# An attention and expert layer on eight cores: the first x halves issued by ScalarE, and a warm-up row of 16 matmuls

**Trace summary.** The page is one execution under the profiler, slowest core; times in us unless marked ns, Lnnn a source line. Parts: engine busy times, 40 slices in busy tenths (PEclk is TensorE's granted clock), DMA queues, the critical chain, the costliest instruction groups (busy, mean ns, idle before and its releaser), DMA issues.

```text
span 637.7 us, 8122 instructions; the slowest of 8 cores (629.1 to 637.7 us)
## 1 busy us (share of the span) xinstructions
PE 615.8 (97%) x3321; PEld 525.2 (82%) x3321; DVE 432.4 (68%) x464; ACT 317.5 (50%) x392; POOL 51.5 (8%) x38
## 2 busy tenths in 40 slices
PE   6999999999999997999999999998988999999997
PEld 4888889999999996899999978887766887788886
DVE  5746877596993675997579546655699984934331
ACT  5255358769765658576556243433665613321100
POOL 1000000000001000000000000000243401441000
PEclk9999999999999999899999999999999999999999
DMA  8999834616799995373251810013343037162511
GB/s 247 317 338 320 294 117 143 203 67 200 251 335 342 295 311 179 132 249 149 99 165 58 307 42 1 1 33 105 127 136 128 1 115 215 33 231 67 197 67 66
DMA packets 27110, 106.59 MB, mean 167 GB/s; under 512 B 3392, under 2 KB 3520, under 8 KB 23488
## 3 DMA queue, kind: packets, MB, share of 16 engines
q1 hardware_dynamic: 24192, 85.09, 40.9%
q10 hardware_dynamic: 2880, 20.97, 10.2%
HBM read 97.66 MB, written 8.39 MB: 166 GB/s over the span
## 4 chain that ended last, share of the span: by engine, by line
PE 78%; DVE 9%; DMA 8%; ACT 3%; issue 2%; SPq 0%; ACTq 0%; DVEq 0%
PE psum L748 25%; PE psum L749 25%; PE psum L750 25%; DMA ws<-kv_u 5%; DVE lo L979 3%; DMA rows<-x 2%; DVE p_lo L1153 1%; DVE zg_lo L1268 1%; DMA xs<-x_u 1%; DVE v_raw L1141 1%; DVE s_raw L1147 1%; ACT rows L571 1%; ACT hi L553 1%; ACT rows L568 1%; PE psum L946 1%
## 5 line engine op out<-in xcount | busy, mean ns | idle before, releaser
L748 PE MATMUL psum<-hi 128*128 128x256 f32 (+1 forms) x800 | 266.5, 333 | 8.3 <-DVE lo L979 4.7
L749 PE MATMUL psum<-lo,hi 128*128 128x256 f32 (+1 forms) x800 | 266.0, 333 | 0.0
L750 PE MATMUL psum<-hi,lo 128*128 128x256 f32 (+1 forms) x800 | 265.1, 331 | 0.0
L748 PEld LDWEIGHTS psum<-hi 128*128 128x128 f32 x800 | 153.0, 191 | 25.8 <-issue 5.3
L750 PEld LDWEIGHTS psum<-hi,lo 128*128 128x128 f32 x800 | 152.9, 191 | 14.6
L749 PEld LDWEIGHTS psum<-lo,hi 128*128 128x128 f32 x800 | 153.0, 191 | 14.3
L979 DVE TENSOR_TENSOR lo<-xs,hi 128x1024 fp32r<-128x1024 f32 x55 | 67.1, 1220 | 47.9 <-ACT hi L553 47.5
L553 ACT ACTIVATE hi<-xs 128x1024 fp32r<-128x1024 f32 x55 | 58.3, 1060 | 78.2 <-PE psum L750 72.8
L979 DVE TENSOR_TENSOR lo<-ws,hi 128x1024 fp32r<-128x1024 f32 x56 | 68.2, 1218 | 18.6 <-ACT hi L553 18.6
L553 ACT ACTIVATE hi<-ws 128x1024 fp32r<-128x1024 f32 x56 | 58.7, 1048 | 4.7 <-PE psum L750 2.9
L553 ACT ACTIVATE hi<-z_ring 128x1024 fp32r<-128x1024 f32 x32 | 33.0, 1050 | 33.6 <-PE psum L750 21.5
(11 more groups left out here) (183 smaller groups left out, 794.4 us busy)
## 6 DMA issues: line engine op xcount, KB each, us to landing
ws<-kv_u SPq DMA_DIRECT2D x48, 512.0 KB, 12.2
xs<-x_u SPq DMA_DIRECT2D x39, 512.0 KB, 12.2
rows<-x ACTq DMA_DIRECT2D x16, 1024.0 KB, 9.6
rows<-a_rows ACTq DMA_DIRECT2D x4, 1024.0 KB, 4.9
z_ring<-a_u SPq DMA_DIRECT2D x8, 512.0 KB, 3.3
z_ring<-x_u SPq DMA_DIRECT2D x8, 512.0 KB, 3.8
z_ring<-b_u SPq DMA_DIRECT2D x8, 512.0 KB, 3.7
res<-x SPq DMA_DIRECT2D x4, 1024.0 KB, 12.4
```

Of the source, the lines that this page charges most:

```text
L748: pe.matmul(target, sh, mh, start=first, stop=False, skip_group_check=shared)
L749: pe.matmul(target, sh, ml, start=False, stop=False, skip_group_check=shared)
L750: return pe.matmul(target, sl, mh, start=False, stop=last, skip_group_check=shared)
```

**Old kernel.**

| what | us |
|---|---|
| median of 3 runs (lowest, highest) | 640.88 (639.37, 669.95) |
| the profiled execution, time of the slowest core | 639.47 |
| its span on the slowest core, core 6 | 637.7 |
| spans of the eight cores | 629.1 to 637.7 |
| TensorE busy with matmuls, core 6 | 615.8 (97%) |
| VectorE, ScalarE busy | 432.4 (68%), 317.5 (50%) |
| chain that ended last | PE 78%, DVE 9%, DMA 8%, ACT 3% |

**Computes.**

```python
xn = layernorm(x)                                   # x: (2, 2048, 2048) f32
qkv = xn @ Wqkv + bqkv                              # three parts of 512 columns
attn = softmax(q @ k.T / sqrt(512))
a = (attn @ v) @ Wo + bo
scores = (xn @ Wq_w.T) @ keys.T                     # router, 64 experts, top 16
gate = softmax of the top 16, spread over the 64 experts
z = (xn @ A_w.T).reshape(.., 64, 8) * gate[..., None]
return x + a + 2.0 * (z.reshape(.., 512) @ B_w.T)
```

**Patch.** ScalarE, and no longer SyncE, issues the two half transfers of the first unit of x; they are the first instructions of its program, ahead of its first rounding. SyncE's other issues keep their order. The warm-up row has 16 matmuls.

```diff
-WARM = 9
+WARM = 16
...
                 unit = UNITS[0]
                 sp.dma_start(raw_place(unit)[:, a, :], source(unit)[:, a * W:(a + 1) * W]
                              ).then_inc(s_raw_in[0] if a else s_first_in[0], 16)
-                sp.dma_start(xs[:, XB[0], 0, a * W:(a + 1) * W], x_u[0, NJ][:, a * W:(a + 1) * W]
-                             ).then_inc(s_x[XB[0]][0] if a else s_first_in[1], 16)
             load_w(0, "A12", 0)
...
+            for a in range(2):
+                act.dma_start(xs[:, XB[0], 0, a * W:(a + 1) * W], x_u[0, NJ][:, a * W:(a + 1) * W]
+                              ).then_inc(s_x[XB[0]][0] if a else s_first_in[1], 16)
             for n in range(N):
                 if n == 0:
                     for a in range(2):
```

**Outcome.** Run time went down by 0.55%.

The changed kernel takes 0.9945 of the time before (95% interval 0.9921 to 0.997). Of 641.0 us that is a gain of 3.5 us (1.9 to 5.1). In some executions two or more cores are granted a lower clock for part of the time (in 25 of 30 with 16 warm-up matmuls, 17 of 51 with nine, 3 of 13 with none and 0 of 10 with 22, among those whose clocks were kept core by core); they lift the plain median of the changed kernel to 644.96 us, the ratios leave them out, and where they left too few others, I compare the slowest core of the dies (cores 0 to 3 and cores 4 to 7) on which every core kept a mean granted clock above 0.98.

A forecast was written before the change was run, and what follows sets the result against it. TensorE was taken to set the pace where the change acts. Gains of 2.3 us (clock) and 0.3 us (issue), less 0.3 us (later wait), left 2.3 us off 640.3 us: 638.0 us expected, range 635.0 to 640.9 us.

The forecast's parts named there:

- TensorE sets the pace at the start, so what it wins there reaches the end: From about 14 us TensorE waits only 5.9 us in four waits, so time won at the start should mostly reach the end.
- Slow products become fast, 2.3 us won: First real matmuls, 8.96 to about 14 us: 11 to 12 run at 0.23 in place of 0.43 us, winning 2.3 us.
- The longer row fills the standstill: Before the first real matmul: seven more warm-up matmuls take at most 3.0 us and fill TensorE's standstill of 3.56 us.
- x issued 0.4 us earlier, so products begin 0.3 us earlier: At the start: x, issued beside the first half of the projection weights, lets the first product start an estimated 0.3 us earlier.
- The table load might come ahead of ScalarE's issues: Rival at the start: 1.28 us load first, x 0.8 us later, clock falls in the gap, 641.3 us; no chance given.
- The later wait might take back 0.3 us: Wait at about 250 us, ending a 19.14 us weight transfer: part of the lead may be lost, an estimated 0.3 us.

**Why the prediction was right in its direction and its main term, and wrong on the issue.**

**The main cause of the 3.5 us won (0.9945, 0.9921 to 0.997) is TensorE's clock at the first real products.** With 16 warm-up matmuls the clock rises inside the row, and the first products follow each other in 0.23 us on most cores, where before they took 0.43 us each until about 11 to 15 us. A longer row alone shows it: with 22 warm-up matmuls and all issues left to SyncE the kernel took 0.9949 (0.9931 to 0.9967) of the time before. With 16 and the old issues the slowest core of a die took 635.0 +- 0.6 us, against 637.6 +- 0.4 before and 634.8 +- 0.8 with the whole change. With the issue by ScalarE alone the kernel took 1.0013 (0.9998 to 1.0028) of the time before.

**TensorE sets the pace at the start, so what it wins there reaches the end: held.** Before, it waits for nothing between 9 and 60 us on core 6, so the transfers keep ahead of it. The prediction counted 5.9 us of waits from there to the end; the same view has more, 13.5 us in all:

```profile
PE psum L884 <- DVE lo L979: 5.9, 5, 1.6
PE psum L884 <- DVE soft L1128: 1.7, 1, 1.7
```

That is still 2% of the span. The kernels with 16 or 22 warm-up matmuls have a lead of 0.65 to 2.2 us at the first matmul of 256 columns (17 to 19 us) and end 2.4 to 3.5 us earlier.

**Slow products become fast, 2.3 us won: the mechanism held, and the size was near.** From the first product to the first matmul of 256 columns the mean of the cores fell from 10.52 to 8.68 us, 1.8 us; without the core that fell back it is 2.0 us. With the row of 16 alone it was 8.45 and 8.72 us in two executions, with the row of 22 8.30 us, so 1.8 to 2.2 us. On the cores where all 36 products kept the step of 0.23 us it was 8.24 to 8.28 us, which is 2.2 to 2.3 us less than the mean before. The core of which the prediction took its 11.5 slow matmuls was an ordinary one (10.67 us); the term falls short where a core falls back.

**The longer row fills the standstill: only in part, and the clock can still fall in the gap.** The prediction let the longer row fill a standstill of 3.56 us, and saw a fall of the clock only as a rival, with x landing late. Because the clock rises inside it, the row of 16 took 5.0 to 6.5 us and not 7, and left a gap of 0.2 to 3.5 us. In four profiled executions with 16 warm-up matmuls, 30 of 32 cores began their products at 0.23 us. Two began slow, after gaps of 2.40 and 2.78 us, and two more fell back after five or six products, behind gaps of 3.39 and 3.50 us. The length of the gap alone does not decide: of the nine cores with gaps of 2.40 to 3.50 us five kept the clock, the longest over a gap of 3.22 us; of the 23 with gaps up to 2.33 us none lost it. All four that lost it had x issued by ScalarE, which makes the gap longer (4 of 16 cores, against 0 of 16 with the old issues). With 22 the gap was at most 1.05 us and none of eight fell back. With 9 none of eight kept a high clock beyond the first product: on four cores the row took its full 4.02 us, with no rise inside it, and on the other four 3.69 to 3.95 us, with a rise at its very end and then a gap of 2.8 to 4.3 us. Taking the row of 9 away cost nothing (1.0008, 0.9993 to 1.0023).

The Trainium skill, "TensorE: Matmul & The Clock Gate", "What's actually happening", says that "the default state is throttled, and activity releases the throttle". The runs agree: without any row the first products took 0.43 us each, and with rows of 16 and 22 the rise came inside the row. The same section says that the number of slow matmuls differs between runs of the same kernel. This case shows such a spread between the eight cores of one execution of before, whose slow products ended at 11.4 to 15.5 us.

**x issued 0.4 us earlier, so products begin 0.3 us earlier: this step failed.** They begin 0.4 us later (mean 9.16 against 8.72 us), in a second execution of the whole change 0.7 us later (9.42), and with the issue changed alone 0.8 us later (9.53, or 9.22 without one late core). The two first halves now travel at the same time, on two queues, and on most cores land almost together. Before, the weight half landed first; ScalarE began to round it at 4.85 us in the mean and was through before x came. Now it begins at 6.93 us, and ScalarE rounds weights and x one behind the other (6.65 and 7.19 us on core 7); in the chain of waits one rounding and two splits, 0.64 + 1.30 us, stand behind the transfer, in place of 0.64 + 0.70 us. What mattered was not when a transfer is issued but when the last of the two is through the rounding and the split. The Trainium skill, "DMA: Bandwidth & Descriptors", "Queues, rings and completion order", says that a DMA engine takes turns between the queues that it has work for. The trace fits this: the first half of the weights, issued at 0.81 us as before, was ready 2.1 us later when the x half stood on another queue. No run tells this from another cause of the delay.

**The table load might come ahead of ScalarE's issues: it did not.** The two issues stand at 0.82 us and take 0.88 us, and the load follows at 1.73 us, done at 3.0 us, well before anything is there to round. The loss came in another way than this rival said.

**The later wait might take back 0.3 us: not decided.** The wait at 250 us and its transfer of 18.7 us are still there. In one trace with the row of 22 these waits are 0.5 us longer in the mean of the cores than before, and half of the lead is lost by 360 us. But the measured gains (2.4 to 3.5 us) are above the leads at the start (0.65 to 2.2 us). Where the rest of about 1 us comes from, if it is there, stays open: the interval of the whole change reaches down to 1.9 us, and no run isolates it.

The forecast sum was 2.3 us: 2.3 for the clock, 0.3 for the issue and 0.3 back. What can be traced of the gain is the clock's; the issue brought nothing at the end, and cost 0.4 to 0.8 us at the first product. That its wrong sign did not spoil the forecast is luck, as its 0.3 us had been set against the 0.3 us of the later wait.

**What to carry to other kernels.**

In this kernel a warm-up row was worth its time only where the clock had risen before it ended and the first real matmul followed closely: nine matmuls of 512 columns were worth nothing, 16 with the x halves issued by ScalarE gave 0.9945 with the clock lost on four of 16 cores, and 22 with the old issues gave 0.9949 with it lost on none of eight. Read it from the step between the first real matmuls (0.43 or 0.23 us), on every core and over the first dozen of them, and not from the busy share. When two operands are both needed and each has still to be prepared, it can pay to let them land one after the other: here the preparation of the first then hid behind the travel of the second, and giving that up moved the first product from 8.72 to 9.16 us.

**What the runs showed of the hardware.**

- With 16 warm-up matmuls TensorE lost the fast level on four of nine cores that stood without work for 2.40 to 3.50 us behind the row, and kept it on the five others and on all 23 with shorter gaps. On two of the four it fell only after five or six products at 0.23 us had run.
- The granted clock in the trace does not show a slow start reliably. In the execution of before, between 10 and 11 us, all eight cores took 0.43 us for each product; the view gives 0.50 for the four on which the clock had risen once, inside the warm-up row, and 1.00 for the four on which it had not. Without the warm-up row the mean over the span was 0.998, although the first products took 0.43 us each for 3.1 to 5.7 us; with nine warm-up matmuls it was 0.996. The step between matmuls shows it.
